# Attention and expert layers in one kernel: idle rows in other memory, stacks over two queues, logits by token, routing and scatters placed anew, last sums in quarters

## The edit

1. The idle rows are made in `rows` (the token rows, not in use yet) in two halves instead of in `fp`, which the first exponentials write; these no longer wait for the store. VectorE's list for the start has them after the first transposition. The x loads from tile 2 on are issued when the weights have come.
2. Four of the twelve stack transfers of the first tile go out on GpSimd's queue.
3. The router's matmul yields logits by token (eight products with the token block as weights, 16 columns each); ScalarE does the exponential and adds one; four transposes and VectorE's addition are gone.
4. d2 and d3 of the last tile but one are scattered at the end of attention; the routing of the last tile takes pairs 4 to 9 instead of 4 to 12, and its 16 scatters come from pair 10 on, two in three pairs (before, 24 scatters in pairs 0 to 23, one a pair). Table and pad stages come earlier by two or three pairs.
5. The last tile's results are loaded, summed and stored in four units of one chunk instead of two units of two.

```diff
     "vector": {
-        "front": ["lnS", "idle0", "wqk", "lnN", "wmax", "xTs", "wscale", "qe0", "qe1", ...
+        "front": ["lnS", "lnN", "wmax", "wqk", "xTs", "idle0", "wscale", "qe0", "qe1", ...
-        "first": ["xTs", "sl1", "su1", "qe0", "at0", ...
+        "first": ["xTs", "sl1", "su1", "idle1", "qe0", "at0", ...
...
     "gpsimd": {
-        "last": ["d2m", "d3m", "d0p", "d1p"],
+        "last": ["d2m", "d3m", "d0p", "d1p", "d2p", "d3p"],
...
-LATER = {-1: ["cnt0", "gG0", "gN0"], 0: ["gA0"], 1: ["gT1", "gS1"], 2: ["gT2", "gS2"], 3: ["gR0", "gL0"], 4: ["gB0", "r0"], 5: ["r1"],
-         6: ["r2"], 7: ["r3"], 8: ["r4"], 9: ["r5"], 10: ["gC0", "r6", "r7"], 11: ["r8"], 12: ["r9"], 13: ["pads0"], 14: ["tb0"],
-         15: ["tb1"], 16: ["tb2"], 17: ["of0"], 18: ["tw0"], 19: ["of1"]}
-LEFT = JT // 2 * TOPK
-for _n in range(2 * JT * TOPK - LEFT):
-    LATER.setdefault(_n, []).append(f"d{_n}")
+LATER = {-1: ["cnt0", "gG0", "gN0"], 0: ["gA0"], 1: ["gT1", "gS1"], 2: ["gT2", "gS2"], 3: ["gR0", "gL0"], 4: ["r0", "r1"],
+         5: ["r2", "r3"], 6: ["r4", "r5"], 7: ["gC0", "r6", "r7"], 8: ["r8"], 9: ["r9"], 10: ["pads0"], 11: ["tb0"],
+         12: ["tb1"], 13: ["tb2"], 14: ["of0"], 15: ["tw0"], 16: ["of1"]}
+for _n in range(JT * TOPK):
+    LATER.setdefault(10 + _n * 3 // 2, []).append(f"d{_n}")
...
-        sp_.wait_ge(s_fill, 1)
-        sp_.dma_start(xg[0:IDLE, :].rearrange("(s p) w -> p s w", p=P), pad_rows).then_inc(s_dm, 16)
+        sp_.wait_ge(s_w, 64)
         for t in range(2, NT):
             load(t)
-        for f in range(NT):
+        for half in range(2):
+            sp_.wait_ge(s_fill, half + 1)
+            sp_.dma_start(xg[half * IDLE // 2:(half + 1) * IDLE // 2, :].rearrange("(s p) w -> p s w", p=P), idle_rows).then_inc(s_dm, 16)
+            tile(half, half)
+        for f in range(2, NT):
             tile(f, f % 2)
...
-        pool.memset(fp[:, :], -1.0).then_inc(s_num, 1)
+        pool.memset(rows[:, :, :, :], -1.0).then_inc(s_num, 1)
...
+        pool.wait_ge(s_hi, 2)
+        stack(pool, 2, 0, qT, 0, q_stack[0], s_stk0)
+        pool.wait_ge(s_hi, 4)
+        stack(pool, 1, 0, kT, 0, k_stack[0], s_stk0)
...
         def exp_relu(which):
...
-                else:
-                    act.wait_ge(s_dm, 16)
                 act.activation(e_b[:, n, :], b_m[bank][:, :], ACT.Exp)
...
         def gA(phase, t, f, n, name):
+            if f == 0:
+                act.wait_ge(s_dm, 32)
...
-            act.activation(lgT[:, :], b_m[bank][0:NE, :], ACT.Exp, scale=-1.0).then_inc(s_lt, 1)
+            if f:
+                act.wait_ge(s_sel, f)
+            act.activation(elg[:, 0, :], b_m[bank][:, 0:JT * NE], ACT.Exp, scale=-1.0).then_inc(s_mf[bank], 1)
+            act.wait_ge(s_mf[bank], u + 1)
+            act.activation(elg[:, 1, :], elg[:, 0, :], ACT.Identity, bias=unit[:, 0:1]).then_inc(s_lb, 1)
...
-        def idle(*_):
-            dve.wait_ge(s_num, NUMBERS)
-            chain(dve.tensor_copy(consts[:, :], numbers))
-            dve.tensor_copy(pad_rows[:, :, D], idle_id)
-            dve.tensor_copy(pad_rows[:, :, D + 2 * TOPK], idle_to).then_inc(s_fill, 1)
+        def idle(phase, t, f, n, name):
+            if n == 0:
+                dve.wait_ge(s_num, NUMBERS)
+                chain(dve.tensor_copy(consts[:, :], numbers))
+            else:
+                dve.wait_ge(s_dm, 16)
+            half = slice(n * NE // 2, (n + 1) * NE // 2)
+            dve.tensor_copy(idle_rows[:, :, D], idle_id[:, half])
+            dve.tensor_copy(idle_rows[:, :, D + 2 * TOPK], idle_to[:, half]).then_inc(s_fill, 1)
...
-            dve.tensor_scalar(sig[:, :], b_m[bank][:, 0:JT * NE], 1.0, None, ALU.add).then_inc(s_mf[bank], 1)
-            dve.wait_ge(s_mf[bank], u + 1)
-            chain(dve.reciprocal(sig[:, :], sig[:, :]))
+            chain(dve.reciprocal(sig[:, :], elg[:, 1, :]))
...
-            for k in range(KD):
-                i = pe.matmul(b_m[bank][0:NE, :], r_raw[:, k, :], x2T[:, k, :], start=(k == 0), stop=(k == KD - 1))
+            for j in range(JT):
+                for k in range(KD):
+                    i = pe.matmul(b_m[bank][:, j * NE:(j + 1) * NE], x2T[:, k, j * C:(j + 1) * C], r_raw[:, k, :],
+                                  start=(k == 0), stop=(k == KD - 1))
             i.then_inc(s_mr[bank], 1)
-        def gB(phase, t, f, n, name):
-            bank, u = turn(phase, t, name.replace("gB", "gR"))
-            pe.wait_ge(s_lt, f + 1)
-            for j in range(JT):
-                i = pe.transpose(b_m[bank][:, j * NE:(j + 1) * NE], lgT[:, j * C:(j + 1) * C], ident[0:NE, 0:NE])
-            i.then_inc(s_lb, 1)
...
-NU = 2 * NT
+UNITS = [(u * CU, CU) for u in range(2 * (NT - 1))] + [(c, 1) for c in range(NC - JT, NC)]
+NU = len(UNITS)
-PADS = list(range(14, 14 + NE))
+PADS = list(range(12, 12 + NE))
```

More of the change, by code:

```diff
@@ L201, in build @@
         fp = sb("front_parts", [P, NE * RW], F32)
-        pad_rows = fp[:, :].rearrange("p (e w) -> p e w", w=RW)
         pad_first = sb("pad_first", [P, NE], I32)
@@ L261, in attention @@
 def attention(st, sb_, ps_, sem, g):
-    x_v, x_all, x_c, ident, lneps, b_m, rows, fp, pad_rows, pad_first, row_table, rowid, words, wordf, xg, s_att, s_tab, s_sct, s_dm, s_fill = (
-        g[k] for k in ("x_v", "x_all", "x_c", "ident", "lneps", "b_m", "rows", "fp", "pad_rows",
+    x_v, x_all, x_c, ident, lneps, b_m, rows, fp, pad_first, row_table, rowid, words, wordf, xg, s_att, s_tab, s_sct, s_dm, s_fill = (
+        g[k] for k in ("x_v", "x_all", "x_c", "ident", "lneps", "b_m", "rows", "fp",
                        "pad_first", "row_table", "rowid", "words", "wordf", "xg", "s_att", "s_tab", "s_sct", "s_dm", "s_fill"))
@@ L267, in attention @@
     (r_raw, bias, tri, index, sig, ch, tmp, pmx, pmn, gt1, gt2, gt3, grk, cmp_, top8, above, key, wsel,
-     comb, wsum, x2T, lgT, selh, upper, ones, consts, slotbase, vsel, topv, eq, idx, excl_, incl,
+     comb, wsum, x2T, elg, unit, selh, upper, ones, consts, slotbase, vsel, topv, eq, idx, excl_, incl,
      tm, firsts, steps, place, diagonal, counted, full, ends, nseg, seg_scratch, nw, st2, mvs, rstd2, nmr) = g["router"]
@@ L301, in attention @@
     veps = sb("veps", [P, 1], F32)
+    idle_rows = rows[:, :, :, :].rearrange("p a j w -> p (a j) w")
     st1 = sb("st1", [P, JT, 6], F32)
@@ L351, in attention @@
     s_stk = [sem("even_tile_stacked"), sem("odd_tile_stacked")]
+    s_stk0 = sem("first_tile_second_copies")
     s_vk = sem("v_kt_hi_ready")
@@ L368, in attention @@
     s_x2c = sem("x2T_ready")
-    s_lt = sem("exp_logits_T_ready")
     s_lb = sem("exp_logits_ready")
@@ L413, in slot, with stack @@
         return (cur[0] + off) % 2
+    def stack(eng, i, part, parts, par, dst, done=None):
+        for half in range(2):
+            eng.dma_start(dst[64 * half + i * HD:64 * half + (i + 1) * HD, :, :].rearrange("d (x k) t -> d x (k t)", x=HX),
+                          parts[part][half * HX * HD:(half + 1) * HX * HD, :, :].rearrange("p k t -> p (k t)")
+                          ).then_inc(done or s_stk[par], 16)
     def sync(sp_):
@@ L417, in load @@
             sp_.dma_start(x_c[:, t * JT:(t + 1) * JT, :], x_v[:, t * JT:(t + 1) * JT, :]).then_inc(s_x[t], 16)
[L419 to L424, removed]
         def tile(f, par):
@@ L430, in tile @@
             sp_.wait_ge(s_hi, f * 4 + 2)
-            stack(0, 0, qT, par, q_stack[par])
-            stack(2, 0, qT, par, q_stack[par])
+            stack(sp_, 0, 0, qT, par, q_stack[par])
+            if f:
+                stack(sp_, 2, 0, qT, par, q_stack[par])
             sp_.wait_ge(s_qlo, f * 2 + 2)
-            stack(1, 1, qT, par, q_stack[par])
+            stack(sp_, 1, 1, qT, par, q_stack[par])
             sp_.wait_ge(s_hi, f * 4 + 4)
-            stack(0, 0, kT, par, k_stack[par])
-            stack(1, 0, kT, par, k_stack[par])
+            stack(sp_, 0, 0, kT, par, k_stack[par])
+            if f:
+                stack(sp_, 1, 0, kT, par, k_stack[par])
             sp_.wait_ge(s_klo, f * 2 + 2)
-            stack(2, 1, kT, par, k_stack[par])
+            stack(sp_, 2, 1, kT, par, k_stack[par])
         load(0)
@@ L465, in gpsimd @@
     def gpsimd(pool):
+        pool.memset(unit[:, :], 1.0).then_inc(s_init, 1)
         pool.memset(lneps[:, :], LN_EPS).then_inc(s_init, 1)
@@ L483, in gpsimd @@
         pool.memset(ones[:, :], 1.0).then_inc(s_rz, 1)
+        pool.wait_ge(s_hi, 2)
+        stack(pool, 2, 0, qT, 0, q_stack[0], s_stk0)
+        pool.wait_ge(s_hi, 4)
+        stack(pool, 1, 0, kT, 0, k_stack[0], s_stk0)
         def d(phase, t, f, j, name):
             if phase == "end":
-                j += LEFT
-                scatter(NT - 2 + j // (JT * TOPK), j // TOPK % JT, (j % TOPK,))
+                scatter(f, j // TOPK, (j % TOPK,))
             else:
@@ L500, in gpsimd @@
         return tiles("gpsimd", {"d": d})
-    N_INIT = 7
+    N_INIT = 8
     NUMBERS = 13
@@ L839, in scores_ @@
         def scores_(phase, t, f, name):
```

(46 more changed lines are left out.)

## What the kernel has to compute

```python
x = x + attn(layernorm(x))        # q, k = elu(.)+1 ; scores = (q k^T) * tril ; out = num / den ; @ Wo.T
h = layernorm(x)
scores = sigmoid(h @ gate_weight.T)              # (4096, 16)
choice = scores + e_bias
# two of four groups by the sum of their two best, then the four best experts inside them
w = scores[topk] / scores[topk].sum()
y = sum_e combine[t, e] * (silu(h @ gate_e.T) * (h @ up_e.T)) @ down_e.T
return x + y
```

## The kernel as it stood

| | before |
|---|---|
| time, median of 3 runs | 670.06 us (669.21 to 673.12) |
| profiled execution, its own time | 672.74 us |
| its span | 670.9 us |
| TensorE (PE) busy | 554.4 us, 83% |
| VectorE (DVE) busy | 464.9 us, 69% |
| ScalarE (ACT) busy | 335.2 us, 50% |
| GpSimd (POOL) busy | 284.4 us, 42% |
| DMA moved | 107.09 MB, mean 160 GB/s |

### Profiler output for the unedited kernel

How to read it: one execution, slowest core, us unless ns; L and a number is a source line. 1 busy time by engine, 2 the same in 40 slices (tenths; PEclk the granted TensorE clock), 3 DMA queues, 4 the chain that set the end, 5 groups by cost and what they waited for, 6 DMA issues and landing times.

```text
span 670.9 us, 15217 instructions
## 1 busy us (share of the span) xinstructions
PE 554.4 (83%) x4691; PEld 429.6 (64%) x4691; DVE 464.9 (69%) x1560; ACT 335.2 (50%) x704; POOL 284.4 (42%) x299
## 2 busy tenths in 40 slices
PE   0539799798897988979987599989999999989860
PEld 0436666565665656656664487867778888867750
DVE  1656889998899989998799644666333333387784
ACT  1327467385373854737444166534455555544430
POOL 4000000063370632706226546367777665655550
PEclk9968899899898998989988579989999999999995
DMA  5970606045070450804575445557776656999955
GB/s 150 318 95 5 92 2 94 3 112 116 35 182 14 107 121 35 180 15 116 112 285 224 132 112 156 149 160 210 218 220 203 177 161 180 362 360 383 395 191 203
DMA packets 63517, 107.09 MB, mean 160 GB/s; under 512 B 10320, under 2 KB 42448, under 8 KB 63440
## 3 DMA queue, kind: packets, MB, share of 16 engines
q1 hardware_dynamic: 42640, 62.23, 34.7%
q0 software_dynamic: 13056, 36.46, 16.4%
q10 hardware_dynamic: 7744, 7.44, 3.2%
HBM read 48.48 MB, written 45.02 MB: 139 GB/s over the span
## 4 chain that ended last, share of the span: by engine, by line
PE 47%; DVE 24%; issue 10%; ACT 9%; POOL 5%; DMA 4%; SPq 1%; ACTq 0%; POOLq 0%; DVEq 0%
PE gate_up L1575 13%; PE y L1592 6%; PE misc L1088 4%; PE misc L1099 3%; PE misc L1555 3%; DVE sc_lo L763 3%; PE scores L1122 3%; POOL expert_results L1417 2%; PE misc L1181 2%; PE num L1162 2%; DMA expert_results<-q_stack,target 2%; PE misc L1199 2%; ACT token_rows L606 2%; PE scores L1129 2%; PE act_T L1584 2%
## 5 line engine op out<-in xcount | busy, mean ns | idle before, releaser
L496 POOL DMA_INDIRECT rows_by_expert<-token_rows,row_index x128 | 129.8, 1014 | 271.2 <-DVE token_rows L924 234.6
L1417 POOL DMA_INDIRECT expert_results<-q_stack,target x144 | 143.4, 996 | 83.8 <-ACT q_stack L1439 50.8
L1575 PE MATMUL gate_up<-we,bT 128*128 x576 | 152.8, 389 | 1.4 <-ACT bT L1425 1.1
L1575 PEld LDWEIGHTS gate_up<-we,bT 128*128 128x128 f32 x576 | 104.5, 195 | 18.0 <-issue 7.1
L763 DVE SCALAR_TENSOR_TENSOR sc_lo<-scores,sc_hi 128x512 f16<-128x512 f32 x128 | 81.9, 683 | 12.6 <-ACT sc_hi L585 12.0
L1592 PE MATMUL y<-we,actT 128*128 x288 | 76.3, 388 | 13.6 <-DVE actT L1507 9.8
L585 ACT ACTIVATE sc_hi<-scores 128x512 f16<-128x512 f32 x128 | 68.9, 605 | 35.5 <-PE scores L1129 34.8
L1439 ACT ACTIVATE q_stack<-y,weight_target 128x256 f32<-128x256 f32 x144 | 60.4, 470 | 46.7 <-DMA expert_results<-q_stack,target 20.7
L1500 DVE TENSOR_TENSOR act<-silu,gate_up 128x256 f32<-128x256 f32 x72 | 30.3, 421 | 66.1 <-ACT silu L1431 66.1
L1425 ACT ACTIVATE bT<-misc 128x512 f32<-128x512 f32 x72 | 42.9, 597 | 63.9 <-PE misc L1555 59.7
L1592 PEld LDWEIGHTS y<-we,actT 128*128 128x128 f32 x288 | 52.9, 190 | 28.2 <-issue 21.8
(11 more groups left out here) (233 smaller groups left out, 1096.1 us busy)
## 6 DMA issues: line engine op xcount, KB each, us to landing
front_parts<-rows_by_expert SPq DMA_DIRECT2D x144, 134.0 KB
results<-expert_results SPq DMA_DIRECT2D x16, 1024.0 KB, 8.1
we<-wexp SPq DMA_DIRECT2D x16, 384.0 KB, 4.7
x_all<-x SPq DMA_DIRECT2D x8, 512.0 KB, 9.2
q_stack<-qT_hi SPq DMA_DIRECT2D x32, 128.0 KB
k_stack<-kT_hi SPq DMA_DIRECT2D x32, 128.0 KB
out<-x_all ACTq DMA_DIRECT2D x16, 256.0 KB, 4.8
expert_results<-q_stack,target POOLq DMA_INDIRECT x144
```

Source lines behind the costliest of these rows:

```text
L496: pool.indirect_dma_start(out=xg[:, :], out_offset=bass.IndirectOffsetOnAxis(ap=idx[:, f % 2, j * TOPK + k:j * TOPK + k + 1], axis=0), in_ ...
L1417: pool.indirect_dma_start(out=y4[:, :], out_offset=bass.IndirectOffsetOnAxis(ap=ids[n % NEXT][:, h, :], axis=0), in_=yb[n % NYB][:, h, :], ...
L1575: i = pe.matmul(out, xT[n % NXT][:, k, h * P:(h + 1) * P], w, start=(k == 0), stop=(k == KD - 1))
```

## Expected

The bound was taken to differ by stage: VectorE's idle wait at the start, GpSimd's wait and scatters in the experts, the load after the last scatter. 670 - 8 - 12 - 2 = 648 us, range 639 to 659.

## Measured

Change in run time: -2.9%.

The kernel after takes 650.91 us (median; 649.88 to 652.95), before 669.81 us; the ratio is 0.9714, 95% interval 0.9679 to 0.9749, that is 19 us less. The profiled execution took 650.38 us.

A forecast was written before the change was run, and what follows sets the result against it.

The forecast's parts named there:

- the start: Before the first scores: VectorE's 8.19 us idle mostly removed, 6 us, and stacks off SyncE's queue, 2 us; together 8 us.
- the experts: Last tile's expert stage: 15 pairs in about 51 us instead of 57, most of GpSimd's 9.83 us wait gone; 12 us.
- the end: After the last scatter: loading in quarters lets the sums begin earlier, saving 2 us.
- the logits by token: Router: four small transposes and a VectorE step traded for more weight loads; about nothing, at most 1 us either way.
- 6 us were to be left: Start: of VectorE's 8.19 us idle, 6 us return, as the weights' maximum and its reduction come onto the path.
- the second queue: Start: taking four of twelve stacks off SyncE's queue should bring the last one 2 us sooner.
- the small loss: Expert stage: a small loss from GpSimd's late start, already set against the 12 us gain; no size of its own given.
- The rival that was feared: Routing squeezed into pairs 4 to 9 delays VectorE's products, weight loads stall TensorE: about 677 us; slower given 0.02.

## Afterwards

### Why the sum came out near and its terms did not

The measured 650.91 us lies 2.9 us above the predicted 648 us and inside the range. That the sum came so near is luck: its terms for the start, the experts and the end were all too large, and a fourth, taken as nothing, brought the most. Measured one by one, the logits by token put alone on the kernel before gave 6.8 us; with the old placing of routing and scatters put back the kernel lost 4.6 us, with the old start 3.6, with the old lists of order 2.0 (within the noise); the end gained 0.9 us by the traces. These are together 18 of the 19 us. Each time is known to within 2 to 3 us.

**The logits by token, taken as even, are the largest single part of the gain.** The step that failed said that trading four small transposes and a VectorE addition for more weight loads comes to nothing, at most 1 us. With this part alone put on the kernel before, the time fell by 6.8 us (ratio 0.9898, 0.9866 to 0.9931), and the five tiles of attention between the last chunk of tile 0 and that of tile 5 fell from 208.54 to 203.48 us at the same granted clock; the full change has 203.54. Not all of these 5.06 us are its own: 1.3 lie in a single tile ahead of the logits' products, where the kernel before ran at a lower clock (0.92 against 0.96). Behind the products each of the five tiles is 0.57 to 0.84 us shorter, 3.4 us in all. The error had two halves. The many weight loads were feared: sixteen pieces with 128-column weights and 16 moving columns take 1.70 us on TensorE, where four pieces with 512 moving columns took 1.82. And the transposes were taken for small because they are busy 0.4 us: they stood between the attention's projection and the scores of the last chunk, TensorE's path, which shortened from 4.86 to 4.19 us in each tile. Five times 0.67 us are the 3.4 us.

That TensorE's work at this place counts in full was shown by doing the eight products twice: in tile 5, at a mean clock of 0.96 with and without them, they made 40.87 us into 44.16, 1.8 us by the work itself and 1.5 by the lower clock right behind it. VectorE's side, 1.03 us of wait for the transposes and 0.22 us of addition in each tile, counts little there: 1.15 us of idle work in its place lengthened three tiles that had the same clock by 0.11 to 0.14 us. The kernel with that idle work was 6.2 us slower as a whole all the same (668.60 against 662.44 us). Its trace puts the rise elsewhere, 3.0 us of it in tile 0, which has no idle work and ran at a clock of 0.86 instead of 0.95; what brought this about stays open.

**The start: 8 us predicted, 5.15 us at the first scores, 3.6 us at the end.** The mechanism held: VectorE no longer idles 8.19 us for the numbers that GpSimd makes, and the first projection came 7.93 us sooner. That the reduction of the weights' maximum would then come onto the path and take part of this back was foreseen, but its size was short: 6 us were to be left, and the stacks began 5.17 us sooner. GpSimd began the reduction 7.29 us after making the numbers, with its input long ready, and VectorE idled 6.03 us for it. Before, GpSimd had stood idle there for as long (7.46 us), but its input came only at the end of that time. The trace puts the gap of 7.29 us, like the 9.3 us ahead of the numbers, to no other instruction. The Trainium skill, GPSIMD Engine Reference, section 2.1 Instruction dispatch, states that the first call of a freshly loaded GpSimd routine pays about 6 us with no instruction of its own in the profile; gaps of 7.3 and 9.3 us here look like that and are longer, and no run here took the cause apart.

The step of the start that failed is the second queue, credited with 2 us: with all twelve stacks back on one queue the first scores came at 43.62 instead of 43.27 us, all of that from a later beginning, although the last transfer was issued 2.2 us later. From first issue to first scores it is 14.7 us with one queue or two. The Trainium skill, DMA: Bandwidth & Descriptors, section Issuing engines are not separate DMA queues, says that transfers of all issuing engines run on the same 16 DMA engines and a second issuer saves only issue time; the run agrees. With the old start put back the kernel took 654.54 us, 3.6 us more, so most but perhaps not all of the 5 us reached the end.

**The experts: 12 us predicted, 7.1 us measured in the stage, 4.6 us in the kernel.** The mechanism was right: GpSimd's wait for the last tile's targets and its row scatters, one a pair, held the stage. In the kernel before, TensorE ran on through pairs 8 to 12 at 3.3 us each during the 9.83 us of that wait, while the four result buffers filled; then pairs 14 to 16 took 5.72, 4.89 and 4.92 us. From pair 13 to pair 33 it took 77.0 us, 12 us more than at TensorE's own pace of 3.24 us a pair. The new placing, with no wait and two scatters in three pairs, took 67.2 us there, 9.7 us less. The step that failed is the small loss set against this: it was larger than thought, and by the chain of the trace it was mostly VectorE's. With the routing squeezed into pairs 4 to 9 the kernel after needed 2.6 us more up to pair 13 (pairs 3 to 13 took 3.74 us each, 3.54 with the old placing alone put back), and pairs 14 and 15 still took 4.27 and 4.16 us, as VectorE's tables stood ahead of the copy that TensorE waits for. In sum, with the old placing put back, the stage from its first product to pair 36 took 136.8 us instead of 129.7, and the kernel 655.48 us, 4.6 us more.

**The end: 2 us predicted, 0.9 us measured.** The load that follows the last scatter fell by 1.74 us (5.64 to 3.90), but sixteen small additions take 6.5 us where eight large ones took 5.4, and the last, smaller store returned 0.4 us. No run has this part alone.

The rival that was feared, more weight loads that stall TensorE and routing that holds up VectorE's products, showed its second half only: those 2.6 us and the two slow pairs.

### What to carry to other kernels

An instruction's worth is not its busy time but where it stands: four transposes, busy 0.4 us, and the form of the products ahead of them made TensorE's path longer by 0.67 us in every tile, while 1.15 us of work on VectorE cost a tile 0.14 us at most. Buffers cover a wait only until they are full: here the four result buffers covered a wait of 9.83 us for five pairs, and the three pairs from the 14th on took 1.6 to 2.5 us more than TensorE's pace. Work that is squeezed together to end a wait holds up what stands behind it, and that loss belongs in the sum. And when an early chain is shortened, look at what had been ready long before its use, as its own delay now becomes the wait.

### What the hardware showed that was not expected

TensorE's granted clock fell to its lower level for some microseconds in attention again and again, and in places that differ between kernels whose work there is identical: tile 0 took 39.6, 42.6 and 39.5 us at 0.95, 0.86 and 0.96 in three kernels that do the same up to its end. That is 3 us of difference, more than the end's term and nearly the start's. No run shows what decides where it falls; the kernel after and the one with all stacks on one queue had it in the same tiles. The effects of the change were therefore read from traces cut at equal points, and where it could be had from stretches with the same clock.

The stacks move slowly: 1.57 MB (twelve of 128 KB) in the 12.9 us from 28.5 us on, 121 GB/s with the DMA engines 92% busy, where late in the expert stage the same engines, busy 90% or more, moved 369 to 385 GB/s.
